# A fused decoder layer: the row maximum taken off by the score contraction itself

## The diff under test

The queries' and keys' tiles get two more rows, 96 and 97. The keys' rows hold 1024; the queries' rows hold minus the row maximum divided by 1024, as a high and a low part in 16-bit floats, so that the contraction over 98 rows subtracts the maximum. The selector matmuls and their constant are gone. The transposed maxima are now laid out per head and half on two partitions, by eight transposes for each unit in place of one, and ScalarE copies 2x1024 elements in place of 16x128. The bias operands have 128 rows, 120 of them zero, in place of 8. The order of the calls is new on every queue.

```diff
+MAX_UNIT = 1024.0
-        bpart = sb("bpart", [8, D], F16)
-        bsel = sb("bsel", [8, 4], F16)
+        bpart = sb("bpart", [P, D], F16)
+        bsel = sb("bsel", [P, 4], F16)
-            qx.append(w[0:96, 0:2048].bitcast(F16).rearrange("p (h q) -> p h q", q=P))
+            qx.append(w[0:98, 0:2048].bitcast(F16).rearrange("p (h q) -> p h q", q=P))
-        nmr = sb("nmr", [16, 2, P], BF16)
-        ps_m = ps_z[0:16, 0:64].bitcast(BF16)
+        ps_m = ps_z[96:98, :].bitcast(F16).rearrange("p (h q) -> p h q", q=P)
...
+            def key_rows():
+                prep.link(pool.memset(keys[96:98, :, :].rearrange("p b w -> p (b w)").bitcast(F16), MAX_UNIT))
+            def all_zeros():
+                prep.link(pool.memset(bpart[:], 0.0))
...
             def att_rowmax(u):
-                wait(act, d_st, 3 * (u - 1))
-                copy(nmr[:, u % 2], ps_m).then_inc(d_mh, 1)
+                copy(qx[b][96:98, 8 * q:8 * q + 8], ps_m).then_inc(d_mh, 1)
...
-                mm(ps_k[t], bsel[:, 1:2].to_broadcast([8, P]), bpart[:], start=True, stop=False)
+                mm(ps_k[t], bsel[:, 1:2].to_broadcast([P, P]), bpart[:], start=True, stop=False)
... (the same for v, q and the output projection)
             def att_maxT(u):
-                pe.transpose(ps_m, nm2[:, u % 2], identb[:]).then_inc(d_mt, 1)
+                for T in range(2):
+                    for g in range(4):
+                        j = 4 * T + g
+                        last = pe.transpose(ps_m[:, 2 * g + T], nm2[:, u % 2, j::8], identh[:], tile_position=(0, 96))
+                last.then_inc(d_mt, 1)
...
             def att_shifted(u, s):
-                    for g in range(2):
-                        for T in range(2):
-                            less(bank[:, g, T * P:(T + 1) * P], T, 2 * s + g, g == T == 0)
-                    mm(bank[:, :, 0:P], identb[:], m.to_broadcast([P, 2, P]), start=False, stop=False,
+                    mm(bank[:, :, 0:P], identb[:], m.to_broadcast([P, 2, P]), start=True, stop=False,
-                        last = mm(bank[:, g], half_rows(kx[b], hd, 0), head_rows(qx[b], hd), start=False, stop=g == 1,
+                        last = mm(bank[:, g], half_rows(kx[b], hd, 0, 98), head_rows(qx[b], hd, 98), start=False, stop=g == 1,
... (the same for the last third, s == 2)
```

The order of the loads, and of VectorE's calls at the start and in the last third (moved calls only):

```diff
             load_x(0)
-            load_window()
-            load_biases()
             load_x(1)
             stage(0)
-            load_ctx(0)
-            load_taps()
-            load_masks()
             stage(1)
             load_ctx(1)
+            load_biases()
+            load_masks()
+            load_ctx(0)
             stage(2)
+            load_window()
+            load_taps()
...
             blends(1)
+            diff_low(1)
+            traj_shift(1)
+            traj_weights(1)
             coefficients(0)
-            diff_low(1)
...
-            quantise(6)
             mid_moments(1, 0)
...
-            quantise(7)
...
             hid_max(1, 3)
+            quantise(6)
             hid_scales(1)
+            quantise(7)
             hid_mult(1, 0)
```

More of the change, by code:

```diff
@@ L245, in link, with head_rows, half_rows @@
                 self.eng.wait_ge(self.s, self.k)
[L247 to L251, removed]
+        def head_rows(t, hd, rows=96):
+            return t[0:rows, 2 * hd:2 * hd + 2].rearrange("p T q -> p (T q)")
+        def half_rows(t, hd, T, rows=96):
+            return t[0:rows, 2 * hd + T]
         def tile_rows(t, tile, g):
-            return t[:, 16 * tile:16 * tile + 16, 64 * g:64 * g + 64].rearrange("p h (s i) -> p s h i", i=8)
+            return t[0:96, 16 * tile:16 * tile + 16, 64 * g:64 * g + 64].rearrange("p h (s i) -> p s h i", i=8)
         def slots(bank):
@@ L282, in decoder_layer @@
         PV_NORM, PV_GT = 3, 5
-        PG_LEN, PG_ONES, PG_IDENT = 4, 5, 6
+        PG_LEN, PG_ONES, PG_ZERO, PG_IDENT = 5, 6, 7, 8
         WV_SUM, WV_SCALE = 1, 3
@@ L352, in load_masks @@
             def load_masks():
-                for dst, src in ((identb, c_identb), (maskc, c_mask), (selc, c_sel)):
+                for dst, src in ((identb, c_identb), (maskc, c_mask)):
                     load(dst[:], src, dcst_in)
@@ L377, in _ @@
             stage(7)
+            stage(9)
             stage(8)
             stage(10)
-            stage(9)
             stage(11)
@@ L465, in all_ones @@
                 assert prep.k == PG_ONES
+            def all_zeros():
+                prep.link(pool.memset(bpart[:], 0.0))
+                assert prep.k == PG_ZERO
             def unit_half():
@@ L484, in ctx_low @@
                 last.then_inc(b_clo[b], 1)
+            key_rows()
             exponents()
@@ L488, in _ @@
             all_ones()
+            all_zeros()
             lengths(0)
             lengths(1)
+            split_low(1)
+            weights(0)
+            unit_half()
             ctx_low(0)
             split_low(0)
-            weights(0)
-            split_low(1)
-            ctx_low(1)
             rstd_traj(0)
             weights(1)
-            unit_half()
             split_low(2)
+            ctx_low(1)
             rstd_traj(1)
@@ L747, in _ @@
             guide_parts()
+            squares(0)
             diff_high(0)
-            squares(0)
+            squares(1)
+            traj_tanh(1)
             traj_tanh(0)
-            squares(1)
-            bias_high()
+            split_high(0)
             diff_high(1)
-            traj_tanh(1)
             traj_exp(0)
-            ctx_high(0)
+            split_high(1)
             own_high(0)
             weights_high(0)
-            split_high(0)
+            own_high(1)
+            traj_exp(1)
+            bias_high()
+            ctx_high(0)
+            weights_high(1)
             window_high(0)
[L761 to L764, removed]
+            ctx_high(1)
+            proj_high("k", 0, 0)
+            proj_high("k", 0, 1)
+            heads_even("k", 0, 0)
             split_high(2)
             split_high(3)
-            ctx_high(1)
+            proj_high("k", 1, 0)
             window_high(1)
             traj_norm(0)
-            proj_high("k", 0, 0)
-            proj_high("k", 0, 1)
+            heads_even("k", 1, 0)
+            proj_high("k", 1, 1)
+            heads_even("k", 0, 1)
             proj_high("x", 0, 0)
             proj_high("x", 0, 1)
-            heads_even("k", 0, 0)
-            heads_even("k", 0, 1)
             traj_norm(1)
-            proj_high("k", 1, 0)
+            proj_high("q", 0, 0)
+            proj_high("q", 0, 1)
+            heads_even("q", 0, 0)
             weight_mean(0)
-            heads_even("k", 1, 0)
-            proj_high("k", 1, 1)
             weight_mean(1)
@@ L794, in _ @@
             att_exp(0, 2)
-            att_rowmax(1)
             att_evict(0)
+            proj_high("x", 1, 0)
+            proj_high("x", 1, 1)
             att_exp(1, 0)
@@ L801, in _ @@
             quantise(1)
+            proj_high("q", 1, 0)
             quantise(2)
-            proj_high("q", 1, 0)
-            att_rowmax(2)
             proj_high("q", 1, 1)
             att_evict(1)
+            heads_even("q", 1, 0)
+            att_rowmax(2)
+            att_rowmax(3)
             att_exp(2, 0)
-            att_high(0)
-            heads_even("q", 1, 0)
             att_exp(2, 1)
             att_exp(2, 2)
-            heads_even("q", 1, 1)
-            att_rowmax(3)
             quantise(3)
-            att_high(1)
             att_exp(3, 0)
             att_exp(3, 1)
+            att_exp(3, 2)
+            heads_even("q", 1, 1)
+            att_high(0)
+            att_high(1)
             att_evict(2)
-            att_exp(3, 2)
+            att_evict(3)
             weight_mean(4)
-            att_evict(3)
             att_rowmax(4)
             att_high(2)
+            att_high(3)
             weight_mean(5)
-            att_high(3)
             weight_mean(6)
@@ L831, in _ @@
             mid_norm(0, 1)
+            att_rowmax(5)
             att_exp(4, 2)
-            quantise(4)
             att_evict(4)
-            att_rowmax(5)
-            x_ints(0)
             att_exp(5, 0)
             att_exp(5, 1)
-            att_rowmax(6)
-            att_high(4)
             att_exp(5, 2)
-            att_exp(6, 0)
+            x_ints(0)
             x_high(0)
             att_evict(5)
-            att_exp(6, 1)
-            att_exp(6, 2)
+            att_rowmax(6)
             x_transposed(0, 0)
             x_transposed(0, 1)
-            att_evict(6)
             att_rowmax(7)
-            quantise(5)
+            att_exp(6, 0)
+            quantise(4)
+            att_exp(6, 1)
+            up_centre(0, 0)
+            att_exp(6, 2)
             att_exp(7, 0)
             att_exp(7, 1)
-            up_centre(0, 0)
             att_exp(7, 2)
             up_centre(0, 1)
+            att_evict(6)
+            att_high(4)
             att_high(5)
+            att_evict(7)
+            quantise(5)
```

(227 more changed lines are left out.)

49 lines of the change are left out of this document (15 added, 34 removed).

## The program it belongs to

```python
x = _layernorm(x + _L0_attn_ref(x, guidance_trajectories))       # window of 8 differences
x = _layernorm(x + _L0_xattn_ref(x, ctx, ctx, Wq, bq, Wk, bk, Wv, bv, Wp, bp))
x = _layernorm(x + _L0_ffn_ref(x, w1, conv_w, conv_b, w2))       # quantised, 512 -> 2048 -> 512
...
def _L0_xattn_ref(q, k, v, ...):                                 # 16 heads of 32
    qh = q @ Wq.T + bq; kh = k @ Wk.T + bk; vh = v @ Wv.T + bv
    scores = einsum('bhqd,bhkd->bhqk', qh, kh) * scale
    scores = where(causal, -inf, scores)
    attn = softmax(scores)
    return einsum('bhqk,bhkd->bhqd', attn, vh) @ Wp.T + bp
```

## Baseline

| what | value |
|---|---|
| time before, median of 3 runs | 222.53 us (222.51 to 223.54) |
| time of the profiled execution | 222.79 us |
| span of its slowest core | 221.0 us (others from 217.8) |
| TensorE matmul busy | 185.1 us (84%) |
| ScalarE busy | 151.3 us (68%) |
| VectorE busy | 147.6 us (67%) |
| selector matmuls (line 1541) | 96, 9.4 us busy |
| chain of waits, share of TensorE | 73% |

### One profiled run, no edit

How to read it: one execution, slowest core, us unless ns; L and a number is a source line. 1 busy time by engine, 2 the same in 40 slices (tenths; PEclk the granted TensorE clock), 3 DMA queues, 4 the chain that set the end, 5 groups by cost and what they waited for, 6 DMA issues and landing times.

```text
span 221.0 us, 3978 instructions; the slowest of 8 cores (217.8 to 221.0 us)
## 1 busy us (share of the span) xinstructions
PE 185.1 (84%) x1530; PEld 120.8 (55%) x1530; DVE 147.6 (67%) x312; ACT 151.3 (68%) x215; POOL 55.5 (25%) x85
## 2 busy tenths in 40 slices
PE   0259298999999999999999889999959998469960
PEld 0237173475757486647554557784647997344420
DVE  0385868715721479286866857569799989993971
ACT  2463839851789275797896989958888584375652
POOL 0103296987460000001212110021300001703342
PEclk9999759999999999999999999999999999959995
DMA  5999952250504000057640000000000000000022
GB/s 114 276 338 271 307 182 90 102 190 3 193 9 184 0 0 3 0 186 221 218 141 0 4 0 3 4 0 3 0 0 0 3 1 0 0 3 0 0 95 95
DMA packets 9026, 17.89 MB, mean 81 GB/s; under 512 B 1064, under 2 KB 2600, under 8 KB 8496
## 3 DMA queue, kind: packets, MB, share of 16 engines
q1 hardware_dynamic: 9008, 17.65, 25.2%
HBM read 16.60 MB, written 1.05 MB: 80 GB/s over the span
## 4 chain that ended last, share of the span: by engine, by line
PE 73%; DVE 13%; ACT 6%; DMA 4%; issue 2%; SPq 1%; POOL 0%; DVEq 0%; POOLq 0%; ACTq 0%
PE ps_y L1442 5%; PE ps_f L1643 5%; DVE work L1133 4%; PE ps_o L1584 4%; DMA work<-in_xn 4%; PE ps_y L1541 3%; PE ps_x L1643 3%; PE ps_f L1669 3%; PE ps_x L1669 3%; PE ps_o L1424 2%; PE ps_x L1611 2%; PE ps_f L1463 2%; PE ps_z L1424 2%; PE ps_f L1611 2%; PE ps_f L1372 2%; PE ps_x L1372 2%
## 5 line engine op out<-in xcount | busy, mean ns | idle before, releaser
L441 POOL TENSOR_TENSOR parts<-oT,parts 128x256 f16<-128x256 f32 x8 | 6.1, 763 | 73.7 <-ACT parts L525 73.7
L1070 DVE TENSOR_REDUCE nmax<-ps_x 128x2 f32<-128x512 f32 (+1 forms) x24 | 15.9, 683 | 5.5 <-PE ps_x L1517 5.1
L395 POOL TENSOR_TENSOR sm<-sm,halves 128x1 f32<-128x1 f32 (+1 forms) x14 | 9.7, 696 | 32.7 <-DVE sm L948 23.2
L449 POOL TENSOR_TENSOR work<-work,on 128x1024 f32<-128x1024 f32 x3 | 8.1, 2707 | 38.7 <-ACT on L525 38.7
L1643 PE MATMUL ps_f<-ctxb,w 128*128 128x256 f16 x128 | 15.2, 273 | 2.9 <-DVE work L1133 2.9
L541 ACT ACTIVATE q8a<-rawb,wsc 128x2048 int8<-128x2048 f32 x8 | 15.7, 1990 | 0.2 <-DVE wsc L932 0.2
L1133 DVE SCALAR_TENSOR_TENSOR work<-ps_f,taps,work 128x255 f32<-128x255 f32 x32 | 13.8, 476 | 2.1 <-ACT work L700 1.8
L535 ACT ACTIVATE junk8a<-rawb 128x2048 int8<-128x2048 f32 x8 | 15.2, 1901 | 0.0
L1643 PEld LDWEIGHTS ps_f<-ctxb,w 128*128 128x128 fp8e4 x128 | 12.2, 98 | 5.3 <-DVE work L1133 3.4
L921 DVE TENSOR_SCALAR w<-q8a 128x2048 fp8e4<-128x2048 int8 x8 | 9.7, 1216 | 4.6 <-ACT q8a L541 4.5
L1442 PE MATMUL ps_y<-parts,wv 128*128 128x256 f16 x96 | 11.9, 273 | 0.0
(11 more groups left out here) (265 smaller groups left out, 498.5 us busy)
## 6 DMA issues: line engine op xcount, KB each, us to landing
rawb<-in_w1T SPq DMA_DIRECT2D x4, 1024.0 KB, 5.6
rawb<-in_w2T SPq DMA_DIRECT2D x4, 1024.0 KB, 6.9
xin<-in_x SPq DMA_DIRECT2D x2, 512.0 KB, 6.3
work<-in_xn SPq DMA_DIRECT2D x2, 512.0 KB, 8.1
rawb<-in_WkT SPq DMA_DIRECT2D x1, 1024.0 KB, 10.5
ctxb<-in_ctxT SPq DMA_DIRECT2D x2, 512.0 KB, 13.3
rawb<-in_WvT SPq DMA_DIRECT2D x1, 1024.0 KB, 11.3
rawb<-in_WqT SPq DMA_DIRECT2D x1, 1024.0 KB, 15.1
```

The lines of the kernel that those rows point to most:

```text
L395: return tt(dst, src, halves[:, e * TT:e * TT + src.shape[1]], ALU.pow)
L1070: dve.tensor_reduce(dst, ps_x[:, (3 * u + s) % 2].rearrange("p (g k) -> p g k", g=heads), AX.X, ALU.max).then_inc(d_mx, 1)
```

## Expected

TensorE was taken to bound the stretch changed (busy 19.98 of 20 us). Terms -6.6 + 1.5 + 1 - 0.5 = -4.6 us took 222.5 to 218.0, eased to 218.4 us, range 214.8 to 222.4.

## Timing with the edit

Run time went up by 38.4%.

The changed kernel takes 308.06 us (median of 4 runs, 307.23 to 310.54) where the kernel before takes 222.83 us beside it: 1.384 times as long, 95% interval 1.375 to 1.393. All eight cores have it, with spans from 302.5 to 305.4 us.

The account below looks back on a forecast made before the run.

Parts of the forecast that it names:

- The early reordering should give about half a microsecond: Early in the kernel, the second sequence's differences go before the first's coefficients; claimed to save about 0.5 us.
- ScalarE pays, I charge 1.5 us: In attention, larger ScalarE copies add 6.1 us and delay shifted scores; with row maxima issued further ahead, charged 1.5 us.
- The selectors' 4.6 us against ScalarE's 1.5: In attention, dropping selector matmuls (7.7 us) for more transposes takes net 4.6 us off TensorE; ScalarE's cost charged 1.5 us.
- Full-height bias: 2 us: At the bias matmuls, full-height operands remove 0.1 us each, 20 times: 2 us saved on TensorE.
- The tail pays 1 us: In the tail, the last two VectorE weight quantisations follow the last hidden maxima, delaying the second feed-forward product: 1 us net.
- The strongest way to end slower: ScalarE limits attention (+6.1 instead of -6.6), late quantisations add 2.4 us; half removed, 225 us. Slower by over 0.5%: 0.11.

## Afterwards

### Why the prediction was wrong

The main cause of the measured outcome is the new order of the calls on the five queues, not the new arithmetic. The kernel before takes 223 us; with the new arithmetic and the old order it takes 220.3; with the old arithmetic and the new order 314.0 (one run); with both new 308.1. Of the 88 us between 308.1 and 220.3, 52 are the order of the loads and of all calls ahead of the first attention unit (with that part alone put back the kernel takes 256.0 us), and 36 the order behind it. Of the 52, 5 pass inside attention.

**"The early reordering should give about half a microsecond": this step failed, and decided the result.** It priced one move on VectorE, the differences of the second sequence ahead of the coefficients of the first, and none of the waits that the new lists create. What that one move is worth was not measured by itself. An engine takes its list strictly in turn. The Trainium skill says so of ScalarE, VectorE and GpSimd in "PSUM — Partial Sum Buffer", section "Engine vs sequencer instructions", and the trace agrees: in the changed kernel GpSimd stands 16.7 us at the value weights, which ScalarE delivers late, while the key weights lie ready behind them. It then stands 22.7 us at a statistic of the first sequence, with the second context behind it, and behind the query weights too. TensorE waits 15.3 us at the first key projection and 13.0 at the second. Moving two calls on GpSimd (the key weights ahead of the value weights, the second context up behind the first) took the kernel from 308.1 to 288.8 us; the second wait was gone, and 10.0 us of the first were left, for the parts of the biases on VectorE. The constants of the window, now issued at 21.4 us behind three weight matrices and both contexts and landing at 28.9, hold TensorE for 6.2 us. ScalarE stands 10.5 us, ahead of the value weights, for a product that comes behind it in TensorE's list, so this load also feeds GpSimd's wait. With the old order of the loads as well the kernel took 283.0 us, 5.8 less. What is left of the 52 us, 27, was shown as a sum only.

**"ScalarE pays, I charge 1.5 us" for attention, with the new order helping: the step took the order for harmless.** GpSimd, VectorE and ScalarE have nearly the same work in the attention stretch in either order, but with the new order there and the front in the old one it lasts 98.0 us instead of 67.6. TensorE's idle time rises from 7.2 to 26.8 us in many waits of up to 4 us, and its mean clock falls from 1.00 to 0.86, which makes 60.4 us of matmuls into 71.2. The prediction had no term for the clock. Over the whole kernel TensorE is busy 200.9 us in the changed order against 176.3 with the same arithmetic in the old one. It does the same matmuls. Waits that end with a read of the one bank of TensorE's output memory that maxima and outputs share make up 10.7 us of the idle time; which moves inside attention cost most stays open.

**The selectors' 4.6 us against ScalarE's 1.5: the saving was right, the charge was too small.** The selectors were to go and leave TensorE 4.6 us less work in attention, for 1.5 us of new waits on ScalarE. In the old order, between the first transposed maxima and the second output projection, TensorE is busy 65.0 us with the selectors (bias operands already at full height) and 60.4 without them: 4.6 less. But its idle time rises from 1.5 to 7.2 us, and ScalarE has 60.1 us of work in 67.6 instead of 54.0 in 66.5. The profile puts 5.4 us of TensorE's waits there down to ScalarE, 0.4 with the selectors. So 5.7 us of waits ate the saving of 4.6. The kernel with both parts takes 220.3 us, the one with the bias operands alone 219.3: the two extra rows gained nothing, and they may have cost up to a microsecond (219.6 to 220.35 against 219.17 to 220.55). The copy was sized well, 1016 ns against 1020 expected.

**"Full-height bias: 2 us": the saving was there, the size too small.** Twenty bias matmuls with 128 rows in place of 8 gave 3.7 us by themselves, since the gap of 0.1 us stood on both sides of each bias matmul and only one was counted.

**"The tail pays 1 us": 4.3.** The late quantisations were named, and their delay was charged too low. From the second output projection to the end the kernel went from 70.8 to 75.1 us. TensorE stands 4.4 us ahead of the second feed-forward product for the last quantised weights on VectorE, a wait that the kernel before does not have.

**The strongest way to end slower was named as ScalarE becoming the limit, 225 us.** ScalarE did take the selectors' gain, but that ends at 220. (Its own terms, 6.1 us of copies and 2.4 of late quantisations, halved for the new order and put on 222.5, give 226.8 and not 225; and the forecast's 222.5 - 4.6 is 217.9, not 218.0. Neither slip decided anything.) The way that ends at 308 was not on the list: a queue that stands at its head for something late while work that is ready, and wanted, lies behind it. The terms that were priced from rows missed by at most about 4 us each; the one that passed over the order missed by 88.

### What to carry to other kernels

Where a kernel runs on fixed lists per engine, a diff that reorders the lists is the change, whatever its title says: for each moved call ask what it waits for, when that arrives in the trace, and which calls behind it other engines need. To judge such a mixture, first run the new arithmetic in the old order. Idle time on TensorE can cost more than itself: behind the wait of 13.0 us twelve products took 4.86 us, where at full clock they take 2.59. And a saving on the limiting engine that is paid for on another can come back entirely as waits: here 4.6 us on TensorE, paid for on ScalarE, which was busy for 81% of the stretch (54.0 of 66.5 us).

### What the runs showed of the hardware that was not expected

A matmul of 8 rows between matmuls of 128 cost 0.1 us on entering and 0.1 on leaving; with zero rows up to 128 both went (0.32 to 0.22 us, and 2.70 to 2.59 for the next twelve, 512 columns each; with 256 columns 0.21 to 0.11 and 1.42 to 1.31).

A memset of two partitions by 8,192 16-bit elements took GpSimd 6.92 us, one of 128 partitions by 512 took 0.53. The row in the kernel after:

```profile
L455 POOL MEMSET keys<- 2x8192 f16 x1 | 6.9, 6920 | 0.3 <-POOLq L1891 0.3
```

A small load right behind large ones can be slow to issue, which delays those behind it; the load after it, of `bsel`, took 0.36 us again. The load queue of the kernel after (start us, us of the issue; two weight matrices go ahead of these rows):

```profile
5.33 1.18 SPq L328 DMA_DIRECT2D ctxb<-in_ctxT  x1
6.55 5.43 SPq L335 DMA_DIRECT2D pt<-in_biases  x1
```

The same load of 16 KB took 1.01 us in the kernel before, where it stands ahead of the weights.
